# Node attention turned over: sources on partitions, counts stored by source

**Profiler page.** One profiled execution on the slowest core, in us unless ns is written; L12 is line 12 of the kernel. 1 busy time (PEld: TensorE's weight loads), 2 busy tenths in 40 slices (PEclk: granted clock), 3 DMA queues, 4 the chain that ended last, 5 costly groups with the idle time before them and its releaser, 6 DMA issues. The chain is left out here.

```text
span 5300.9 us, 81192 instructions
## 1 busy us (share of the span) xinstructions
PE 4164.0 (79%) x24539; PEld 3659.8 (69%) x24540; DVE 2418.4 (46%) x4229; ACT 1984.8 (37%) x3279; POOL 863.0 (16%) x800
## 2 busy tenths in 40 slices
PE   2688885774749967776997997997599789699576
PEld 2577764763639944775886886885599679699454
DVE  4455558875340032116995995896411220100423
ACT  1433315872410042334664664665143210210422
POOL 1787760001610000220000000000122100000001
PEclk9688888995979978898998998998699889899788
DMA  4434322441343210421110110111222333133000
GB/s 142 132 107 115 107 77 101 181 180 49 110 127 146 110 33 0 155 66 46 59 53 35 55 58 29 60 56 39 71 69 68 91 121 150 66 137 154 1 18 26
DMA packets 171637, 450.49 MB, mean 85 GB/s; under 512 B 26533, under 2 KB 110989, under 8 KB 155150
## 3 DMA queue, kind: packets, MB, share of 16 engines
q1 hardware_dynamic: 135502, 351.88, 18.8%
q0 software_dynamic: 36032, 97.42, 6.5%
HBM read 352.96 MB, written 106.48 MB: 87 GB/s over the span
## 5 line engine op out<-in xcount | busy, mean ns | idle before, releaser
L2494 PE MATMUL p_acc<-p_H,p_eT 125*125 125x256 f32 x3750 | 823.5, 378 | 0.0
L2494 PEld LDWEIGHTS p_acc<-p_H,p_eT 125*125 125x125 f32 x3750 | 695.2, 187 | 106.0
L1119 POOL DMA_INDIRECT p_message<-edge_table,p_index x425 | 504.9, 1188 | 131.1 <-issue 120.3
L2041 DVE TENSOR_REDUCE p_mean<-F 128x1 f32<-128x3125 f32 x10 | 34.0, 3403 | 930.4 <-PEq L89 930.4
L1336 PE MATMUL p_acc<-p_message,p_spread 125*125 125x260 f32 x1666 | 423.7, 421 | 28.6 <-issue 28.6
L1795 ACT ACTIVATE p_hid<-p_up,p_b1s 128x125 f32<-128x125 f32 x764 | 272.8, 366 | 394.0 <-PE p_up L1771 350.8
L1336 PEld LDWEIGHTS p_acc<-p_message,p_spread 125*125 125x125 f32 x1666 | 346.9, 210 | 97.5 <-issue 30.5
L1771 PEld LDWEIGHTS p_up<-p_xT,p_w1s 128*128 128x128 f32 x3056 | 374.6, 198 | 51.5 <-issue 34.3
L1771 PE MATMUL p_up<-p_xT,p_w1s 128*128 128x125 f32 x3056 | 382.2, 282 | 33.7 <-issue 13.8
L1779 PE MATMUL p_down<-p_w2s,p_hid 128*125 128x256 f32 x1528 | 360.0, 384 | 9.1 <-ACT p_hid L1795 8.1
L2417 ACT ACTIVATE p_eT<-p_turned 125x500 f32<-125x500 f32 (+1 forms) x525 | 251.5, 539 | 204.3 <-PE p_turned L2487 187.7
(11 more groups left out here) (480 smaller groups left out, 6934.0 us busy)
## 6 DMA issues: line engine op xcount, KB each, us to landing
sums_first<-edge_sums SPq DMA_DIRECT2D x48, 1250.0 KB
p_second<-edge_sums SPq DMA_DIRECT2D x48, 1250.0 KB
p_count<-edge_counts SPq DMA_DIRECT2D x75, 762.9 KB
edge_sums<-p_sums SPq DMA_DIRECT2D x32, 1250.0 KB, 4.5
edge_counts<-p_total SPq DMA_DIRECT2D x32, 610.4 KB
p_w1s<-in_L_ffn_W SPq DMA_DIRECT2D x16, 1024.0 KB
p_got<-made SPq DMA_DIRECT2D x25, 560.0 KB
p_dst_all<-dst_row SPq DMA_DIRECT2D x25, 531.2 KB, 4.2
```

What stands on the lines that cost most here:

```text
L1119: pool.indirect_dma_start(message[:, m, k, :], None, table, bass.IndirectOffsetOnAxis(ap=index[:, m, k:k + 1], axis=0)).then_inc(landed[m] ...
L2041: then(dve.tensor_reduce(mean[:, h:h + 1], F[:, h], AX_X, ALU.add))
L2494: last = pe.matmul(acc[:, s, 0:C], eT[:, r % 4, a % 4], H[:, a, 0:C], start=(a == 0), stop=(a == T - 1))
```

**Timings so far.**

| what | value |
|---|---|
| median of 3 runs | 5302.24 us (5300.18 to 5304.52) |
| the profiled execution, its own time | 5302.62 us |
| its span in the trace | 5300.9 us |
| granted TensorE clock, mean over the span | 0.884 |
| busy share of the span: PE, DVE, ACT, POOL | 79%, 46%, 37%, 16% |
| bytes moved by DMA | 450.49 MB, mean 85 GB/s |
| products of the three attentions (L2494), first to last start | 2480.0 to 3654.7 us |
| `count_edges`, its stores to `edge_counts` (L944), first to last | 860.5 to 1185.6 us |

**Task.**

```python
def gat_conv(x, src, dst, W, a_src, a_dst, b):
    h = x @ W
    s = h @ a_src
    d = h @ a_dst
    alpha = jax.nn.leaky_relu(s[src] + d[dst], NEG_SLOPE)      # 0.2
    m = jax.ops.segment_max(alpha, dst, num_segments=n)
    ex = jnp.exp(alpha - m[dst])
    denom = jax.ops.segment_sum(ex, dst, num_segments=n)
    w = ex / (denom[dst] + 1e-16)
    out = jax.ops.segment_sum(h[src] * w[:, None], dst, num_segments=n)
    return out + b
...
x = jax.nn.gelu(gat_conv(x, src, dst, W1, as1, ad1, b1), approximate=False)   # and again with W2, W3
```

**Modification.**

`attend_nodes` is written anew. 125 sources lie on partitions, and strips of destinations lie in the free dimension: one strip of one tile (125 destinations) first, then six of four tiles (500). A batch is a strip with 5 of the 25 source tiles, so there are 35 batches for each attention. Per batch ScalarE lifts (5 operations), VectorE adds a row of the destinations, ScalarE bounds (5 operations) and takes the exponentials, VectorE multiplies by the counts, and TensorE uses the result directly as its stationary operand, with a column of ones in H that gives the denominator. The transposes of the weights and the copies of them out of PSUM are gone. The maxima still come from rows by destination: VectorE reads them from a table of penalties (`edge_absent`, BF16), made once in `count_edges`. `count_edges` now also stores the counts by source as 32-bit floats (`edge_sources`), with a second buffer for `turned`. `add_left_edges` writes the new tables too.

```diff
 def count_edges(...):
-        turned = ph.sb("turned", [P, T, GD])
+        turned = ph.sb("turned", [ROWS, 2, T, GD])
-        total = ph.sb("total", [GD, N], U16)
+        total = ph.sb("total", [GD, N], BF16)
...
             def keeps(j, odd, i, m, blocks=TB):
                 act.wait_ge(sums_stored[m], i * 16 + 16)
+                act.wait_ge(sources_stored[m], i * 16 + 16)
...
-                    act.activation(total[:, a * P:e * P], flip[0:GD, f % 4, 0:(e - a) * P], ACT.Copy).then_inc(flip_kept, 1)
+                    act.activation(total[:, a * P:e * P], flip[0:GD, f % 4, 0:(e - a) * P], ACT.Relu, bias=big[:, 0:1], scale=-BIG).then_inc(flip_kept, 1)
...
                 sp.dma_start(weights[bass.ds(j * ROWS, ROWS), :], sums[:, m].rearrange("p h d -> p (h d)")).then_inc(sums_stored[m], 16)
+                sp.dma_start(sources[bass.ds(j * ROWS, ROWS), :], turned[:, m].rearrange("p h d -> p (h d)")).then_inc(sources_stored[m], 16)
                 sp.wait_ge(flip_kept, (j + 1) * len(FLIPS) + 4)
-                sp.dma_start(counts[bass.ds(j * GD, GD), :], total[:]).then_inc(stored, 16)
+                sp.dma_start(absent[bass.ds(j * GD, GD), :], total[:]).then_inc(stored, 16)
...
+STRIP = 4
+FIRST_GROUP = NG - 1
+ORDER = (FIRST_GROUP,) + tuple(range(FIRST_GROUP))
+STRIPS = ((T - 1, 1),) + tuple((a, STRIP) for a in range(0, T - 1, STRIP))
+BATCHES = len(STRIPS) * NG
+SLOTS_E = 4
+SLOTS_C = 2
+PENS = 2
+def maxima_plan():
+    plan = [[] for _ in range(BATCHES)]
+    for n in range(1, len(STRIPS)):
+        tiles = STRIPS[n][1]
+        begin, end = max((n - 1) * NG - 3, 0), (n - 1) * NG + 2
+        for a in range(tiles):
+            plan[begin + a * (end - begin) // tiles].append(DONE[n] + a)
+    return plan
...
 def attend_nodes(...):                                    # SP
+            def pens(c):
+                if c >= PENS:
+                    sp.wait_ge(masked, c - PENS + 1)
+                t = TILES[c]
+                sp.dma_start(pen[0:128, c % PENS], absent[t * P:t * P + 128, :]).then_inc(pen_ready[c % PENS], 16)
+            def counts(v):
+                if v >= SLOTS_C:
+                    sp.wait_ge(weighed, v - SLOTS_C + 1)
+                i, at = ORDER[b], 0
+                for j, many, _ in pieces(n):
+                    sp.dma_start(count[:, v % SLOTS_C, at:at + many],
+                                 sources[j * ROWS:(j + many) * ROWS, i * GT * GD:(i + 1) * GT * GD].rearrange("(j p) c -> p j c", p=ROWS)
+                                 ).then_inc(count_ready[v % SLOTS_C], 16)
...                                                        # DVE
+            def maximum(c):
+                dve.wait_ge(pen_ready[c % PENS], (c // PENS + 1) * 16)
+                dve.tensor_tensor_reduce(out=seen[:], in0=S[:], in1=pen[0:P, c % PENS], scale=1.0, scalar=0.0, op0=ALU.subtract,
+                                         op1=ALU.max, accum_out=top[:, t:t + 1]).then_inc(masked, 1)
+            def adds(v):
+                dve.wait_ge(lifted, v + 1)
+                dve.tensor_tensor(slot(v), slot(v), across[:, n % 2, 1, 0:wide_of].unsqueeze(1).to_broadcast([P, GT, wide_of]), ALU.add).then_inc(added, 1)
+            def weigh(v):
+                dve.wait_ge(raised, v + 1)
+                dve.wait_ge(count_ready[v % SLOTS_C], 16 * loads_by(v % SLOTS_C, v))
+                for _, many, wide_of in pieces(n):
+                    e = slot(v)[:, :, begin:begin + many * wide_of].rearrange("p k (j d) -> p k j d", j=many)
+                    by = count[0:P, v % SLOTS_C, at:at + many].rearrange("p j (k d) -> p k j d", k=GT)[:, :, :, 0:wide_of]
+                    last = dve.tensor_tensor(e, e, by, ALU.mult)
+            def outs(n):
+                for a in range(tiles):
+                    dve.wait_ge(acc_done, DONE[n] + a + 1)
+                    then(dve.tensor_scalar(den[:, a:a + 1], acc[:, a, C:C + 1], 1e-16, None, ALU.add))
+                    then(dve.reciprocal(den[:, a:a + 1], den[:, a:a + 1]))
+                    dve.scalar_tensor_tensor(out=out[:, first + a], in0=acc[:, a, 0:C], scalar=den[:, a:a + 1],
+                                             in1=b_all[:], op0=ALU.mult, op1=ALU.add).then_inc(acc_free, 1)
+            for v in range(BATCHES):
+                if v + 1 < BATCHES:
+                    adds(v + 1)
+                weigh(v)
+                if n and b == 0:
+                    outs(n - 1)
+                for c in MAXIMA[v]:
+                    maximum(c)
...                                                        # ACT
+            def lifts(v):
+                if v >= SLOTS_E:
+                    used(act, v - SLOTS_E)
+                for k in range(GT):
+                    last = act.activation(slot(v)[:, k], across[:, n % 2, 0, 0:STRIPS[n][1] * P], ACT.Relu, bias=s_high[:, t:t + 1], scale=0.8)
+                last.then_inc(lifted, 1)
+            def exponents(v):
+                act.wait_ge(added, v + 1)
+                for k in range(GT):
+                    act.activation(slot(v)[:, k], slot(v)[:, k], ACT.Relu, bias=s_low[:, t:t + 1], scale=-1.0).then_inc(bounded, 1)
+                act.wait_ge(bounded, (v + 1) * GT)
+                act.activation(slot(v), slot(v), ACT.Exp, scale=-1.0).then_inc(raised, 1)
+            for v in range(BATCHES):
+                exponents(v)
+                if v + 2 < BATCHES:
+                    lifts(v + 2)
...                                                        # PE
+            for v in range(BATCHES):
+                pe.wait_ge(weighed, v + 1)
+                for a in range(tiles):
+                    if n and b == 0 and a < STRIPS[n - 1][1]:
+                        pe.wait_ge(acc_free, DONE[n - 1] + a + 1)
+                    for k in range(GT):
+                        last = pe.matmul(acc[:, a, 0:C + 1], slot(v)[:, k, a * P:(a + 1) * P], H[:, ORDER[b] * GT + k, 0:C + 1],
+                                         start=(b == 0 and k == 0), stop=(b == NG - 1 and k == GT - 1))
```

More of the change, by code:

```diff
@@ L724, with count_edges @@
 ROWS = 128
-def count_edges(nc, g, counts, weights):
+def count_edges(nc, g, absent, sources, weights):
     with Phase(nc) as ph:
@@ L769, in count_edges @@
         sums_stored = [ph.sem(f"sums_stored{m}") for m in range(2)]
+        sources_stored = [ph.sem(f"sources_stored{m}") for m in range(2)]
         block = ph.block()
@@ L952, in _, with add_left_edges @@
                 sp.wait_ge(sums_stored[m], 8 * GROUPS + 16)
+                sp.wait_ge(sources_stored[m], 8 * GROUPS + 16)
             sp.wait_ge(stored, 16 * GROUPS + 16)
-def add_left_edges(g, run, counts, weights):
+def add_left_edges(g, run, absent, sources, weights):
     def begin(ph, block):
@@ L2224, in begin, with attend_nodes @@
         return begin
-def attend_nodes(nc, g, counts, XT, loads, turn, last, out):
-    W = 6
+STRIP = 4
+FIRST_GROUP = NG - 1
+ORDER = (FIRST_GROUP,) + tuple(range(FIRST_GROUP))
+STRIPS = ((T - 1, 1),) + tuple((a, STRIP) for a in range(0, T - 1, STRIP))
+TILES = tuple(t for first, tiles in STRIPS for t in range(first, first + tiles))
+DONE = tuple(sum(tiles for _, tiles in STRIPS[:n]) for n in range(len(STRIPS) + 1))
+assert DONE[-1] == T
+BATCHES = len(STRIPS) * NG
[10 more added lines that the diff above has]
+    return plan
+def attend_nodes(nc, g, absent, sources, XT, loads, turn, last, out):
+    MAXIMA = maxima_plan()
     with Phase(nc) as ph:
-        e_room = ph.sb("e_room", [128, 2, N])
-        e = e_room[0:P]
+        own = ph.sb("own", [128, 2, GT, STRIP * P])
+        spare = XT[0:P].rearrange("p h n -> p (h n)")
+        flat = [own[0:P, k].rearrange("p k n -> p (k n)") for k in range(2)]
+        flat += [spare[:, k * GT * STRIP * P:(k + 1) * GT * STRIP * P] for k in range(2)]
         taken = [0]
@@ L2249, in attend_nodes @@
             ph.sems.append(loaded)
+        room_of = own[:, 1].rearrange("p k n -> p (k n)")
+        x_tile = room(GT * KH * P).rearrange("p (k h n) -> p k h n", k=GT, h=KH)
+        wide = room(KH * P).rearrange("p (h n) -> p h n", h=KH)
         prod = room(C)
         col = room(KH)
-        wide = room(KH * P).rearrange("p (h n) -> p h n", h=KH)
-        x_tile = room(GT * KH * P).rearrange("p (k h n) -> p k h n", k=GT, h=KH)
-        H = ph.sb("H", [P, T, C + 1])
+        H = ph.sb("H", [P, T, C + 2])
         S = ph.sb("S", [P, N])
[L2256 to L2267, removed]
+        seen = ph.sb("seen", [P, N], BF16)
+        pen = ph.sb("pen", [128, PENS, N], BF16)
+        count = ph.sb("count", [128, SLOTS_C, GT, GT * GD])
+        s_high = ph.sb("s_high", [P, T])
+        s_low = ph.sb("s_low", [P, T])
+        d_of = ph.sb("d_of", [P, T])
+        top = ph.sb("top", [P, T])
+        both = ph.sb("both", [P, 2, 2, STRIP])
+        rows8 = ph.sb("rows8", [2 * STRIP, P])
+        pick = ph.sb("pick", [2 * STRIP, 2 * STRIP, P])
+        across = ph.sb("across", [P, 2, 2, STRIP * P])
+        den = ph.sb("den", [P, STRIP])
```

(236 more changed lines are left out.)

148 lines of the change are left out of this document (46 added, 102 removed).

**Forecast.** TensorE was taken to bound the attention, with all three engines nearly level after the change. From 5302 us, 110 saved in three attentions and 20 added in `count_edges` gave 5212 us, range 5120 to 5300.

**Outcome.** Change in run time: +0.92%.

The kernel takes 5352.41 us (median of 6 runs, 5348.2 to 5357.78) where it took 5302.61 (median of 6): a ratio of 1.0092, interval 1.0079 to 1.0105. It is slower by about 50 us.

A forecast was written before the change was run, and what follows sets the result against it.

The forecast's parts named there:

- The transposes go, the products stay: TensorE in each attention: 74.5 us of transposes vanish, while the products, now 257 columns wide, stay at about 276 us.
- 349 in all: TensorE's work in each attention before the change: 274.5 us of products plus 74.5 us of transposes.
- The loop to beat: The attention loop of the kernel before, taken as about 350 us.
- the promised 110: Three attentions together save about 110 us, after a somewhat costlier prologue.
- All three engines nearly level: Changed attention: TensorE about 276 us, VectorE 283 (three passes, 256, plus about 27 of smaller work), ScalarE near 240.
- 20 us of waits and 8 us more at the two ends: Attention loop: allowance for batches passing from ScalarE to VectorE twice and then to TensorE, and for both ends.
- A somewhat costlier prologue: Start of the attentions: somewhat more time than before, already counted in the saving of about 110 us; no separate size.
- 20 us in `count_edges`: 1.28 MB more stored per group puts DMA at 0.83 busy; the single buffer `total` may return late, costing 20 us.
- The loads, 61 MB an attention instead of 20: Attention loads: with the chain between ScalarE and VectorE, they could stretch a loop to 360 us.
- the 310 that were forecast: Attention loop after the change: about 310 us, where it took about 350.
- The named way to a slower time: Loop stretched to 360 us, `count_edges` store-bound at 1.5 us a group: 5380 us; chance of slower 0.13.

**Why the prediction was wrong.**

The main cause is the order of two queues. The changed attention works through strips of destinations, a first one of one tile and six wide ones of four. Before each wide strip two rows of its destinations make a turn-around: they are turned on TensorE, copied by ScalarE, spread over the partitions on TensorE and copied by ScalarE again. ScalarE, two batches ahead (a batch is a strip with 5 of the 25 source tiles), stood in its queue until TensorE reached the turn and the spread: 58.9 us of waiting in the first attention, about 10 us a strip. That took its lead, and TensorE then idled and ran some products behind its gaps at a lower granted clock. With the turn, the spread, the copies and the maxima placed up to two batches earlier and all work unchanged, the kernel took 5226.2 us, 126 us less than the 5352.4 of the change and 76 less than the kernel before. With the maxima alone moved it took 5320.7, so the larger part, 94.5 us, came only with the turn, the spread and the copies.

Step by step:

- **The transposes go, the products stay; this frees some 75 us of TensorE an attention.** Right in kind. With the turn-around moved, the 24 tiles of the six wide strips take 273 us, against 323 at the 13.4 us a tile of the kernel before, so 49 us of this were there to be had in them.
- **"Its work there is 274.5 us of products and 74.5 us of transposes for each attention, 349 in all".** Too large by 13 us. TensorE worked from the first product to the last without a gap, and that stretch lasts 336 us. Of the 74.5 us of transposes only 69.9 lie in it, as those of the first tile stand ahead of the first product; and the groups overlap at their edges, which a sum of busy times counts twice, 8 us in all. The loop to beat was 336, not 350, which alone takes some 40 us off the promised 110.
- **All three engines nearly level, VectorE 283 us, ScalarE near 240.** The sizes were fair: in the 360 us from the first product to the last VectorE was busy 270 us and ScalarE 271. ScalarE has the more because each of the ten operations of a batch on 500 elements takes 0.70 us and a next one starts 0.60 us behind it. Neither engine was full, and with the turn-around moved ScalarE does the same 242 us in the six strips while these take 273.
- **"I allow 20 us of waits and 8 us more at the two ends".** This is the step that failed. Of the 360 us, about 271 are products (1250 at 0.217 us, the pace of a stretch without gaps) and 14 the spreads; 75 us are idle time and slow products, where 28 were allowed. Some 45 of them lie in the six wide strips (30 idle, the rest slow products), where moving the turn-around gave back 42, of which 9 come with the maxima alone. The other 30 lie in the first strip, which takes 44 us for one tile. There VectorE has seven maxima of 3.4 us to do while TensorE has 11 us of products, and is busy 39 of 45 us; that this is what holds the strip up is read from the trace and was not tested, but with the turn-around moved the strip still took 43 us, with VectorE busy 42 of 43.
- **The spreads were left out of the sum.** The pieces of both rows for four tiles take 2.0 us of TensorE a strip, 14 us an attention with all strips.
- **A somewhat costlier prologue.** It became shorter, 48.2 us to the first product instead of 59.7. Before, the transposes of the first tile stood ahead of that product with 5 us; what makes up the other 6 us stays open.
- **20 us in `count_edges`, because the store brings `total`, the buffer of the turned counts, back late.** That the size was close, 27 us, is luck, for the reason was a minor one. With the store alone the kernel before took 5309.1 us, 7 more, with the DMA engines 0.78 busy at 304 GB/s, and ScalarE waited 8.6 us for `total` where it waited 3.6. The new form of the operation that makes the penalties, Relu with a bias by partition in place of a copy, brought it alone to 5325.9 us, 24 more: 224 operations of some 86 ns more each give 19 us, and the span of the stores grew by 20.7. The Trainium skill says this on its page "ScalarE: Activation LUTs", section "What ACT_TABLE_LOAD costs": a bias that is a pointer by partition adds about 93 ns to an operation. The traces come near it, with 685 against 599 ns, and an estimate of some 95 ns from the exponentials with and without a bias.
- **The loads, 61 MB an attention instead of 20, as a way to a slower time.** They did not matter: data moved at 153 GB/s in the wide strips, and VectorE waited 0.3 us for a load of the counts in all three attentions.

The direction was wrong because the 110 us of gain stood on a loop to beat that was overstated by 13 us and on 28 us for waits and ends where 75 were lost, 42 of them to the order of the queues. With that order mended, the stretch from the first product to the last took 316 us, near the 310 that were forecast, and the three attentions with their GELU phases 103 us less than before, near the 110. That the second number comes so near is in part luck: the loop saved 20 us an attention and not 40, and the prologue, which was to cost a little more, saved 13. The named way to a slower time had a loop of 360 us, which is what it took, but laid it to the chain between ScalarE and VectorE and to the loads; the costly wait was the one between ScalarE and TensorE, once a strip.

**What to carry to other kernels.**

When an engine runs ahead of another by design, look for every small result that travels back to it: each one stops the leader in its queue until the follower comes to the place where it is made, and the lead is gone. Write such producers into the follower's queue as early as their inputs exist, and count places in queues, not only busy times. Where a bound is read from one engine's rows, take the length of a stretch without gaps and not the sum of its groups; and where operations stand on the path that sets a stage's pace, price their form: here a bias of zeros, with Relu in place of a copy, cost 86 ns each time.

**What the runs showed of the hardware.**

- The same products ran at two paces. In the first strip after the change the granted clock is 0.65, and 0.50 from 2503 to 2508 us, where ten matmul instructions took 4.6 us, 0.46 us each, behind a gap of 4.5 us; three of the five groups of ten in this strip took 4.6 us and two 3.9 and 4.1. In the stretches without gaps, at a granted clock of 0.99, eighty took 17.5 us, 0.22 us each. Those are the 1.2 and 2.4 GHz levels. Behind gaps of only 2.0 to 3.7 us a batch of 40 took 10.6 us in several strips and 8.9 in others, so a short gap cost either nothing more or another 1.7 us; what decides between the two stays open.
- An operation of ScalarE from SBUF to SBUF on 500 elements with a bias by partition lasts 0.697 us, but five of them take 3.11 us, so that the next begins some 0.60 us after the one before; the overlap is about 0.09 us. The Trainium skill gives, on its page "ScalarE: Activation LUTs", section "What ACT_TABLE_LOAD costs", an overlap of about 93 ns between operations back to back. The trace agrees.
- Stores of three kinds, 3.2 MB a group, went out at 304 GB/s over 330 us beside the work of three engines, and slowed the groups by 3 us of 325.
